# Embedding lookup from one merged table of 50,000 rows of 336 numbers: 16 gathers in place of 48

## The edit

The host lays the three tables into one of 50,000 rows of 336 numbers (1,344 bytes): row n holds the row of the table that token n belongs to, in that table's columns, and zeros elsewhere. One gather per tile brings whole rows, indexed by the token ids as loaded. The three index computations on VectorE go away, and all 16 gathers stand ahead of the four powers in GpSimd's stream. The zeroing of the rows and the waits on it stay, and so does all that follows.

```diff
-            pool.wait_ge(s_idx, 1)
             pool.wait_ge(s_mh, 1)
+            pool.wait_ge(s_ids, 16)
...
                 for t in range(c * TPC, (c + 1) * TPC):
-                    for i in range(3):
-                        pool.indirect_dma_start(
-                            rows[:, t, EOFF[i]:EOFF[i] + EMB[i]], None, tables[i][:, :],
-                            bass.IndirectOffsetOnAxis(ap=idx[:, i, t:t + 1].bitcast(U32), axis=0),
-                            bounds_check=CUTS[i + 1] - CUTS[i] - 1, oob_is_err=False,
-                        ).then_inc(s_g[c], 16)
-                if c:
-                    norm(c - 1)
-            norm(NC - 1)
+                    pool.indirect_dma_start(
+                        rows[:, t, :], None, a["table"][:, :], bass.IndirectOffsetOnAxis(ap=ids[:, t:t + 1].bitcast(U32), axis=0),
+                        bounds_check=CUTS[3] - 1, oob_is_err=False).then_inc(s_g[c], 16)
+            for c in range(NC):
+                norm(c)
...
             dve.memset(rows[:, 0:TPC, :], 0.0).then_inc(s_zero, 1)
-            dve.wait_ge(s_ids, 16)
-            for i in range(3):
-                last = dve.tensor_scalar(idx[:, i, :], ids[:, :], float(-CUTS[i]), None, ALU.add)
-            last.then_inc(s_idx, 1)
             dve.memset(rows[:, TPC:, :], 0.0).then_inc(s_zero, 1)
...
-                    pe.wait_ge(s_g[t // TPC], 16 * 3 * TPC)
+                    pe.wait_ge(s_g[t // TPC], 16 * TPC)
...
+    table = np.zeros((CUTS[3], EW), np.float32)
+    for n, part in enumerate((i["L0_tok_head_weight"].T[:CUTS[1]], i["L0_tok_tail_weight_0"].T, i["L0_tok_tail_weight_1"].T)):
+        table[CUTS[n]:CUTS[n + 1], EOFF[n]:EOFF[n] + EMB[n]] = part
```

More of the change, by code:

```diff
@@ L90, in embed_phase @@
         ids = sb("e_ids", [P, NT], I32)
-        idx = sb("e_idx", [P, 3, NT], I32)
         rows = sb("e_rows", [P, NT, EW])
@@ L107, in embed_phase @@
         s_zero = sem("e_rows_zeroed")
-        s_idx = sem("e_idx_ready")
         s_id = sem("e_ident_made")
@@ L126, in embed_phase @@
         ident, h, XT = g["ident"], g["h"], g["XT"]
-        tables = [a["head_rows"], a["tail0_rows"], a["tail1_rows"]]
         @block.sync
@@ L2298 @@
         wq1[1, :, rows, rows] = heads[:, hd]
+    table = np.zeros((CUTS[3], EW), np.float32)
+    for n, part in enumerate((i["L0_tok_head_weight"].T[:CUTS[1]], i["L0_tok_tail_weight_0"].T, i["L0_tok_tail_weight_1"].T)):
+        table[CUTS[n]:CUTS[n + 1], EOFF[n]:EOFF[n] + EMB[n]] = part
     arrays = {
         "x": i["x"].reshape(T),
-        "head_rows": i["L0_tok_head_weight"].T[:CUTS[1]],
-        "tail0_rows": i["L0_tok_tail_weight_0"].T,
-        "tail1_rows": i["L0_tok_tail_weight_1"].T,
+        "table": table,
         "head_proj": i["L0_tok_head_weight_proj"].T,
```

## What the kernel has to compute

```python
# tables: head (5000 x 256), tail 0 (15000 x 64), tail 1 (30000 x 16)
for i in range(3):
    mask = (x >= CUTOFF_ENDS[i]) & (x < CUTOFF_ENDS[i + 1])
    idx = jnp.where(mask, x - CUTOFF_ENDS[i], 0)
    emb = tables[i][idx]
    y = y + jnp.where(mask[..., None], einsum('bsd,dh->bsh', emb, projs[i]), 0.0)
h = y * 16.0
...   # four blocks read _layernorm(h)
```

## Where the time went without the edit

| what | value |
|---|---|
| time, median of 3 runs | 1430.92 us (1428.34 to 1432.08) |
| the profiled execution | 1430.34 us, its span 1428.7 us |
| PE busy over the span | 1154.4 us (81%) |
| POOL busy over the span | 328.7 us (23%) |
| the 48 gathers, busy on POOL | 48.6 us (32.0 for the tails, 16.6 for the head) |
| last normalised column tiles copied out (ACT `XT`) | start 89.09 us |
| first matmul of the blocks | 96.36 us |
| first use of `b_wqkv` waited for its load | 7.3 us |
| 84 indirect stores to `xe` late in the kernel, from issue to landing | 3.5 / 5.0 / 5.5 us (min / median / max) |

### Its profile

The page is one execution under the profiler, slowest core; times in us unless marked ns, Lnnn a source line. Parts: engine busy times, 40 slices in busy tenths (PEclk is TensorE's granted clock), DMA queues, the critical chain, the costliest instruction groups (busy, mean ns, idle before and its releaser), DMA issues. The chain is left out here.

```text
span 1428.7 us, 15787 instructions
## 1 busy us (share of the span) xinstructions
PE 1154.4 (81%) x4501; PEld 641.4 (45%) x4501; DVE 694.2 (49%) x1944; ACT 591.0 (41%) x963; POOL 328.7 (23%) x325
## 2 busy tenths in 40 slices
PE   2565999999999999999999874563987778756772
PEld 1442444444444444444444433441554445445651
DVE  1215465455654556545564414654879854422220
ACT  1233456544555445554555220130674552023441
POOL 6700000000000000000000000007001764426774
PEclk9767999999999999999999985785898878979997
DMA  1020011120111101111111110027743210159996
GB/s 16 8 90 0 0 41 63 49 77 23 40 63 48 64 35 40 63 48 59 41 41 41 41 45 12 9 82 128 125 82 60 97 56 22 57 170 221 219 224 122
DMA packets 58030, 97.23 MB, mean 68 GB/s; under 512 B 11729, under 2 KB 39322, under 8 KB 57720
## 3 DMA queue, kind: packets, MB, share of 16 engines
q1 hardware_dynamic: 37800, 55.94, 15.1%
q0 software_dynamic: 20176, 40.65, 10.8%
HBM read 55.33 MB, written 53.00 MB: 76 GB/s over the span
## 5 line engine op out<-in xcount | busy, mean ns | idle before, releaser
L429 PE MATMUL b_ring<-b_H,b_w 128*128 128x512 f32 x512 | 224.8, 592 | 0.0
L429 PE MATMUL b_ring<-b_X1T,b_w 128*128 128x512 f32 x512 | 223.5, 594 | 0.0
L623 POOL TENSOR_TENSOR b_rstd<-b_veps,b_mhalf 128x4 f32<-128x4 f32 x32 | 32.6, 1017 | 707.3 <-DVE b_veps L69 707.3
L429 PE MATMUL b_ring<-XT,b_wqkv 128*128 128x512 f32 x384 | 174.7, 599 | 7.3 <-DMA b_wqkv<-in_wqkv 7.3
L429 PEld LDWEIGHTS b_ring<-b_X1T,b_w 128*128 128x128 f32 x512 | 96.4, 191 | 116.3 <-issue 109.6
L429 PEld LDWEIGHTS b_ring<-b_H,b_w 128*128 128x128 f32 x512 | 96.1, 190 | 115.3 <-issue 115.3
L579 ACT ACTIVATE b_H<-b_ring,b_cur 128x512 f32<-128x512 f32 x128 | 88.0, 687 | 76.9 <-PE b_ring L429 69.8
L429 PEld LDWEIGHTS b_ring<-XT,b_wqkv 128*128 128x128 f32 x384 | 71.4, 193 | 86.1 <-issue 78.2
L1762 DVE TENSOR_REDUCE a_nmax<-a_pA 128x2 f32<-128x512 f32 x128 | 85.0, 688 | 45.6 <-PE a_pA L1473 43.6
L680 DVE RECIPROCAL b_rec<-b_den 128x1024 f32<-128x1024 f32 x16 | 104.8, 6553 | 0.6
L1734 ACT ACTIVATE a_ET<-a_pB 128x512 f32<-128x512 f32 x128 | 74.3, 595 | 58.5 <-PE a_pB L1495 57.2
(11 more groups left out here) (287 smaller groups left out, 1772.8 us busy)
## 6 DMA issues: line engine op xcount, KB each, us to landing
xe<-b_nil POOLq DMA_DIRECT2D x16, 1284.0 KB, 5.3
x_wt<-in_wexp SPq DMA_DIRECT2D x32, 384.0 KB, 4.4
x_rows<-xe SPq DMA_DIRECT2D x32, 321.0 KB, 4.8
b_w<-in_w SPq DMA_DIRECT2D x8, 1024.0 KB, 5.4
b_wqkv<-in_wqkv SPq DMA_DIRECT2D x4, 768.0 KB, 4.7
qparts<-q_part SPq DMA_DIRECT2D x24, 128.0 KB, 2.0
a_right<-qparts SPq DMA_DIRECT2D x16, 192.0 KB, 4.9
a_left<-qparts SPq DMA_DIRECT2D x16, 192.0 KB, 5.2
```

What stands on the lines that cost most here:

```text
L429: last = pe.matmul(bank[:, :], lhsT(k), rhs(k), start=(k == 0), stop=(k == n_k - 1))
```

## Measured

The edit saved 2.5% of the run time.

The changed kernel takes 1394.17 us (median of 8 runs, 1392.54 to 1395.96), the kernel before 1429.94 us (median of 8 runs, 1426.69 to 1432.19). The ratio is 0.9751, 95% interval 0.9739 to 0.9763: 34 to 37 us faster. The profiled execution of the changed kernel was its fastest, 1392.54 us, and that of the kernel before took 1430.34 us, so the two traces differ by 37.8 us where the medians differ by 35.8.

A forecast was written before the change was run, and what follows sets the result against it. GpSimd's gather issue bounds the first 90 us, afterwards TensorE: last group's start 10.8 + 8.9 + 2 x 10.7 = 41.1, plus 2 and 1.5, less 1, gives 43.6 for 71.6 us; 1430.9 - 28 = 1402.9 us, predicted 1403, range 1396 to 1409.

The forecast's parts named there:

- This mechanism: First 90 us: GpSimd issuing gathers is the bound, 0.99 us each plus 0.3 us until the next; TensorE waits 42.8 us.
- 2 us was forecast: Embedding: 2 us added because the first power waits behind all gathers and the transposes behind tile 6 wait for it.
- The first group's start: Embedding: fourth gather starts near 8.1 us, TensorE 2.7 us later at about 10.8 us; 1.5 us added for full rows.
- 1.5 more for full rows: Embedding gathers: 1.5 us added because rows of 1,344 bytes land later than the mostly dropped ones.
- the length of a group: TensorE in the embedding: 8.9 us for the first group of four tiles, 10.7 us for a later one.
- 18.4 us from the last group's start to the end: Embedding's last stretch: the 18.4 us after the last group's start stay as in the kernel before.
- restarts of TensorE that fall away: Embedding: 1 us taken off because TensorE no longer restarts after waits.
- The 28 us of the forecast: Embedding: last group starts at 43.6 us in place of 71.6, the rest to the end unchanged, so 28 us saved.
- the restart of the pipeline: Embedding groups after a wait: ScalarE pipeline restart keeps length 10.2 us and end 17.5 us at any clock; no chance given.
- The other side: Embedding gathers: scattered 67 MB table reads land so late that nothing is saved, about 1434 us; chance of slower 0.02.

## Review

### Why the prediction was right in direction and too small in size

**The main cause: GpSimd paid 1.3 us per gather, and two thirds of the gathers went away.** The profile before showed TensorE waiting four times for gathered rows, 42.8 us together, while GpSimd issued 48 gathers, with only the powers between them, until 70 us. With 16 gathers the last is out at 26 us, one wait of 12.4 us is left, and the embedding ends 35.25 us earlier; the time fell by 35.8 us, from 1429.94 to 1394.17. The changed kernel with the former order of gathers and powers still took 1398.85 us; with 32 short gathers into an unread tile added to that, it took 1428.34 us, as before the change. So the number of gathers on GpSimd is the cause, not the bytes, the table's layout or the index arithmetic. This mechanism was forecast.

**Issuing all gathers first is a side matter.** Taken alone, with 48 gathers, it made the kernel slower, 1438.14 us, because the first power then waits for all of them and TensorE stands 24.62 us at the transposes behind it. With 16 it costs a wait of 1.3 us at those transposes (2 us was forecast) and saves a wait of 3.03 us for the third group's rows, 1.7 us in all. The medians with and without it differ by 4.7 us; of the rest, by the traces, 0.8 us lies in the first group and 2.0 us in the first round of the blocks, which the order does not touch and where TensorE's clock differed (last section).

**The first group's start was right by luck.** The forecast let the fourth gather start at 8.1 us and TensorE 4.2 us later (2.7 as before and 1.5 more for full rows), at 12.3 us; it was 12.41. The fourth gather started 1.2 us later than that, at 9.27 us, because the first one started at 5.02 us and not at 4.2 and took 1.3 us itself, and TensorE followed it after 3.1 us, 1.1 us sooner. The two errors cancel. Full rows land 3.0 us after issue (median) where the mostly dropped ones took 2.4: 0.6 us more, not 1.5.

**The step that failed: the length of a group.** The forecast added up 10.7 us for each of the two middle groups and 18.4 us from the last group's start to the end, both read from the kernel before, where each such group follows a wait of over 6 us. There the granted clock (the share of full speed in the profile) was 0.50 for the first 4 us. The change removes these waits, and with them the slow start: the granted clock is 1.00 through the later groups, up to the final transposes, and a group takes 7.96 us (30.71 to 38.67). The only term in the forecast for this was 1 us taken off in all for "restarts of TensorE that fall away". The forecast had 22.4 us for the two middle groups (2 x 10.7, plus 2 for the wait for the power, less that 1); they took 17.46 us (21.21 to 38.67), the wait of 1.3 us for the power included: 4.9 us less. The last stretch, from the last group's start to the final copies, fell from 17.48 us to 15.17 us where the forecast had it unchanged: 2.3 us. The 28 us of the forecast + 4.9 + 2.3 = 35.2 us, which is what the trace shows. Against the forecast's 1403 us the median is 8.8 us lower; 7.2 us of that are these two terms, and 1.0 us is the median of the kernel before, 1429.94 us in the measurement beside the changed kernel and 1430.92 in the forecast. Of the 2.74 us by which a middle group was too long, 0.56 us was a window cut too wide (38.00 to 48.70 for a group from 38.09 to 48.23), 0.16 us comes from counting to the end of its last product and not to the next group's first transpose, which starts before that end, and 2.02 us was the clock. The rows read for the forecast had said so: their clock column was 0.77 and 0.69 for these stretches and 1.00 for the first group, although that last figure does not fit the first group's durations (last section).

With TensorE kept at work through the waits of the kernel before, by products nobody reads, these groups became 7.96 us long too, and the last stretch 15.17 us; the time stayed at 1430.47 us, because the products held the last group up by 3.8 us. So it is the idle time that made them long, by way of the clock, and not the restart of the pipeline. The Trainium skill, in "TensorE: Matmul & The Clock Gate", section "What's actually happening", states that the array's clock falls to 1.2 GHz when it has been idle and returns to 2.4 GHz under sustained work; the trace before agrees, with 0.50 after waits of 5.0 to 6.9 us, and 0.93 and 0.90 over the rest of two of these groups.

**The other side did not come.** It was feared that scattered reads from a table of 67 MB would land late. Full rows landed in 3.0 to 3.4 us while 137 GB/s were moved (12.40 to 16.60 us), and TensorE never waited for them again. For a single DMA from GpSimd the Trainium skill, "DMA: Bandwidth & Descriptors", section "Anatomy of one DMA — SWDGE (gpsimd) path", gives 2.0 us and the bytes at 436 GB/s, for these 172,032 bytes an estimate of 2.4 us; the 3.0 us measured are more, and no run here shows why.

**Behind the embedding** everything moved with it: the blocks' first load is 35.26 us earlier, the first stores to the experts' buffer 36.47 us (1101.75 to 1065.28). Of the 1.2 us between the two, 1.0 lies in the blocks' first round and is of the size by which that stretch differs from one kernel's trace to another's (last section).

### What to carry to other kernels

Count indirect DMAs before bytes: each cost GpSimd 1.3 us whether it brought 1,344 bytes per partition, 64, or dropped most of its rows at the bounds check, so tables that are read with the same ids belong side by side in one. The price here was memory: 67 MB for the merged table where the three had 11 MB. Where a change removes a wait, do not carry over the duration of the work behind that wait: look at the granted clock of the window, and read the duration from a stretch at the clock that the work will have. Issue ahead only what is short enough; a small operation behind a long row of DMA issues on the same engine holds everyone who needs it, as TensorE stood 24.62 us here with all 48 gathers ahead of the powers.

### What was unexpected of the hardware

- The clock column can stand at 1.00 over work at half speed. The first group's first six projection products took 2.80 us in the changed kernel under a granted clock of 1.00; six in the same place of a group took 2.93 us at 0.50 and 1.56 us at 1.00. By its durations the first group began at the lower level although no fall was recorded, and its next six, 1.46 us, took what six take at the higher level.

```profile
14.01 2.80 PE L197 MATMUL e_pY<-e_proj,e_rowsT 128*128 128x256 f32 x6
16.98 1.46 PE L197 MATMUL e_pY<-e_proj,e_rowsT 128*128 128x256 f32 x6
22.34 1.56 PE L197 MATMUL e_pY<-e_proj,e_rowsT 128*128 128x256 f32 x6 [0.30 <-ACT e_rowsT L224]
...
39.63 2.93 PE L208 MATMUL e_pY<-e_proj,e_rowsT 128*128 128x256 f32 x6
```

(The last line is from the kernel before.) So the first group took 8.80 us although it has no normalised tiles to transpose, 36 instructions where a later group has 44 in 7.96 us. In the changed kernel with the former order of gathers and powers, the second tile's six products took 1.99 us and not 1.46, and the first group 9.69 us, with the same work and the same gathers up to there.
- A wait of 3.03 us left the clock at 1.00; the waits of 5.04, 6.39, 6.76 and 6.92 us in the kernel before were followed by 0.50.
- The same stretch of the blocks, from their first load (`b_vec`) to the second load of `b_wqkv`, took 142.62 us before and 141.61 us after, 143.64 us in the changed kernel with the former order, 142.37 with 32 short gathers added to that, and, in the kernel before, 141.43 us with all gathers first and 141.37 with TensorE kept at work through its waits, though none of these changes touches it. The 24 products at its head took 12.18 us in the changed kernel at a mean granted clock of 0.87, 12.84 us before at 0.82, and 13.42 us in the changed kernel with the former order at 0.78; the next eight 5.76 us at 0.63 in the changed kernel and 6.38 us at 0.57 with the former order. So the clock came back at differing points, and with these figures that accounts for 1.9 of the 2.0 us between the changed kernel and the one with the former order. Why it came back earlier in one trace than in another was not tested.
